# A pre-norm attention and ternary feed-forward block on one core: all 64 attention steps as one pipeline with its stages a step apart, rotary products taken from PSUM

## Chip, core and metric

The kernel runs on one core of a Trainium2 chip. The metric is device time in microseconds (us), lower is better. Its engines run side by side and meet at semaphores: PE (TensorE: matrix products, with PEld, its weight loads), DVE (VectorE), ACT (ScalarE), POOL (GpSimd), and SP, which here issues all DMAs. Each engine works through its own instructions in the order in which they were written.

## What is computed

For `x` of 1024 tokens by 256, with 16 heads of 128 and a window of 128 keys:

```python
x = x + attn(layernorm(x), wq, wk, wv, wo)
x = x + ffn(layernorm(x), w1, b1, w2, b2)
# attn: q, k, v = h@wq, h@wk, h@wv, by heads; q and k rotated (x1*cos - x2*sin, x2*cos + x1*sin)
#       scores q.k / sqrt(128) for q-128 < k <= q, softmax, times v, heads joined, @ wo
# ffn:  w1q, w2q = w rounded to -1, 0, 1 against its mean |w|;  gelu(h @ w1q.T + b1) @ w2q.T + b2
```

## The kernel before

Products that need more than one pass are made with every operand split into a high part (fp32r) and the rest: `xT_hi`/`xT_lo`, `qk_hi`/`qk_lo`, `rot_hi`/`rot_lo` and so on; three passes stand for one product.

Work goes by **steps** n = 0 to 63: four steps a head (j = n % 4, each a block of 256 tokens), heads in pairs, eight steps a pair. In the same step the projection for four steps later runs. A **chunk** m is one projected 128 by 512 block: q or k (c % 2) of one half of the tokens (c // 2), four a head.

One chunk's way: PE `project` (L351, six 512-wide passes into a bank `PR`), ACT `copy_proj` (L581, PR to `turn`), SP `swap` (L249, two DMAs that exchange the halves of the 128 partitions into `swapped`), POOL `rotate` (L1021 swapped*sin), DVE `times_cos` (L757 turn*cos), POOL `rotate` (L1024, their sum), ACT `rothi` (L586), DVE `rotlo` (L784).

One step's way: PE `scores` (L387, into a bank `SC`), DVE `merge` (L798 to L806: the two key blocks merged by a predicated copy, the row maximum, and a third instruction that scales and negates it), ACT `exps` (L592), DVE `inverse_sum` (L811), ACT `scale_probs` (L600), PE `transpose_probs` (L396, into `PT`), DVE `mask_pt` (L818, into `probsT`), PE `weigh_v` (L409, into `OT`), ACT `ot_hi` (L610), DVE `ot_lo` (L824). Once a step PE also has a filler of twelve 256-wide passes in a bank `VO`: `project_v` (L369, copied out by ACT, L606) or `project_out` (L428, added to `xres` by DVE `add_out`, L829).

Order within a step is written out by hand on each engine in its `pair_steps`. PE: transposes of n-1, project n+4, filler, then scores of n+1 and weigh_v of n-1 in either order. DVE: merge n, mask_pt n-1, rotlo of chunk n+2, inverse_sum n, times_cos of chunk n+3, add_out, ot_lo n-1. The eight projections of a pair come head by head, and so do its steps.

Ahead of the loop, x is normalised in two halves of four 128-token tiles (`tile_stats`, `moments`, `rsqrt` on POOL, `normalise` L744), transposed on PE (`transpose_x`) and split (`xt_hi`, `xt_lo`). After it the same follows for the second layer norm; then sixteen feed-forward products `h` (L526: eight 128-wide blocks f for each half of the tokens), ACT's gelu into `turn` (L708), the high part (DVE L964 or ACT L713), the rest (DVE L970 or POOL L1105), and then all eight output tiles (L542). The ternary weights are made in the last pair and behind it: of w1 one half on POOL (L1037 to L1045), one on DVE (L845, L853); of w2 the lower comparison on POOL (L1049, 128 by 2048 at once, behind `rsqrt(1, 0)`), the rest on DVE (L860, within the feed-forward stage).

Of the kernel before, what the change touches and what calls it, by code (L numbers as in the profile page):

```python
# [12 lines left out]

# [4 lines left out]
def preln_block_kernel(nc, x, wq, wk, wv, wo, w1t, b1, w2t, b2, cos_t, sin_t, in_prev, mask_t, ident, out):  # L18

# [14 lines left out]
    LAST = 8 * PAIRS - 1  # L43
    assert T == 1024 and D == 256 and F == 1024

    with ExitStack() as ctx:
# [21 lines left out]
        o_hi = sb("o_hi", [P, 2, D], F32R)  # L68
        o_lo = sb("o_lo", [P, 2, D], F32R)
        turn = [sb(f"turn{c}", [P, 512]) for c in range(4)]  # L70
        swapped = [sb(f"swapped{c}", [P, 512]) for c in range(4)]
# [4 lines left out]
        nothing = sb("nothing", [P, P])  # L76
        ident_sb = sb("ident_sb", [P, P])
        probs = [sb(f"probs{i}", [P, 2, P]) for i in range(2)]
        rowmax = sb("rowmax", [P, 2, 2])
# [24 lines left out]
        cos_product = w2_raw  # L104
# [13 lines left out]
        gelu_tmp = turn  # L118
# [15 lines left out]
        w12_in = [sem(f"w{k + 1}_in") for k in range(2)]  # L134
# [21 lines left out]
        proj_copied = sem("proj_copied")  # L156
# [7 lines left out]
        max_done = sem("max_done")  # L164
# [23 lines left out]
        glo_done = [sem("glo_dve"), sem("glo_pool")]  # L188
# [27 lines left out]
        def _(sp):  # L220
# [3 lines left out]
            def load_head(head, a):  # L224
# [321 lines left out]
        def _(act):  # L549
# [152 lines left out]
            for k in range(2 * NF):  # L702
# [11 lines left out]
                if k == 4:  # L714
                    xt_hi(1, 1)
# [431 lines left out]
```

## Time and profile before

| | us |
|---|---|
| median of 3 runs (range) | 395.04 (394.19 to 397.13) |
| profiled execution, device time | 393.5 |
| its span, first to last instruction | 391.4 |
| busy in the span: PE, DVE | 358.2 (92%), 353.3 (90%) |
| busy in the span: ACT, POOL | 241.1 (62%), 243.8 (62%) |
| mean granted TensorE clock | 0.983 |

The profiled execution lies 1.5 us below the median, and its span 2.1 us below its own device time. The share of busy time is over the whole span; an instruction that waits for a lock after it has begun counts as busy, and the ends of matrix products are modelled, so distances between starts tell more than durations on PE.

### The profile page before, as it was taken

How to read it: one execution, taken by the hardware profiler on the slowest of the kernel's cores; microseconds unless marked ns; L12 is line 12 of the kernel's file. 1: busy time of each engine (PE TensorE's matmuls, PEld its weight loads, DVE VectorE, ACT ScalarE, POOL GpSimd, SP SyncE). 2: the span in 40 equal slices, each digit the busy share in tenths (PEclk: the TensorE clock that was granted, in tenths of full speed). 3: DMA queues.
4: the chain of work that ended last, by engine and by line, in shares of the span. 5: the costliest groups of instructions: out<-in, count | busy, mean ns of one | idle time of the engine just before them, and what ended most of it. 6: DMA issues, size and time to landing. Idle time of an engine off the chain costs nothing.

```text
span 391.4 us, 7121 instructions
## 1 busy us (share of the span) xinstructions
PE 358.2 (92%) x2418; PEld 322.0 (82%) x2418; DVE 353.3 (90%) x660; ACT 241.1 (62%) x686; POOL 243.8 (62%) x186
## 2 busy tenths in 40 slices
PE   6977899999999999999999999999999988859697
PEld 5866788888888888889888988889888887757597
DVE  5978889999899989999999999989999999999971
ACT  2547878766776667666766676667667656417510
POOL 2336666666666666658665866666666548746970
PEclk9998999999999999999999999999999999969989
DMA  7863533233423342334233423342223220000002
GB/s 222 253 211 90 139 79 98 54 84 81 110 54 82 80 109 57 80 82 107 55 81 83 107 55 82 80 108 57 55 54 67 70 55 1 2 0 0 2 27 82
DMA packets 28147, 31.27 MB, mean 80 GB/s; under 512 B 3280, under 2 KB 19152, under 8 KB 28112
## 3 DMA queue, kind: packets, MB, share of 16 engines
q1 hardware_dynamic: 28112, 30.82, 30.2%
q8 instruction: 20, 0.33, 0.4%
q14 instruction: 15, 0.12, 0.1%
HBM read 12.98 MB, written 1.05 MB: 36 GB/s over the span
## 4 chain that ended last, share of the span: by engine, by line
DVE 48%; PE 21%; issue 13%; ACT 12%; POOL 2%; DMA 2%; SPq 1%; DVEq 0%; POOLq 0%
DVE gT_lo L784 10%; DVE probsT L818 6%; DVE rowmax L804 5%; ACT probs L600 5%; DVE turn L757 5%; PE VO L428 4%; PE PR L351 4%; DVE SC L801 4%; PE OT L409 4%; DVE negmax L806 3%; ACT gT_hi L610 3%; PE SC L387 3%; DVE SC L798 2%; DVE gT_lo L824 2%; ACT probs L592 2%
## 5 line engine op out<-in xcount | busy, mean ns | idle before, releaser
L1024 POOL TENSOR_TENSOR turn<-turn,swapped 128x512 f32<-128x512 f32 x60 | 78.0, 1300 | 81.9 <-DVE turn L757 81.8
L1021 POOL TENSOR_TENSOR swapped<-swapped,sin_sb 128x512 f32<-128x512 f32 x60 | 80.8, 1347 | 30.3 <-DMA swapped<-turn 29.6
L409 PE MATMUL OT<-probsT,v_sb 128*128 128x128 f32 x480 | 66.1, 279 | 5.4 <-DVE probsT L818 5.3
L592 ACT ACTIVATE probs<-SC,negmax 128x128 f32<-128x128 f32 x128 | 45.9, 363 | 36.4 <-DVE negmax L806 36.4
L409 PEld LDWEIGHTS OT<-probsT,v_sb 128*128 128x128 f32 x480 | 58.9, 191 | 10.1 <-DVE probsT L818 10.1
L784 DVE TENSOR_TENSOR gT_lo<-turn,gT_hi 128x512 fp32r<-128x512 f32 x62 | 65.9, 1063 | 0.3 <-ACT gT_hi L586 0.2
L600 ACT ACTIVATE probs<-probs,rinv 128x128 f32<-128x128 f32 x128 | 44.5, 395 | 28.4 <-DVE rinv L811 28.3
L586 ACT CAST gT_hi<-turn 128x512 fp32r<-128x512 f32 x64 | 39.7, 620 | 33.1 <-POOL turn L1024 29.8
L351 PE MATMUL PR<-xT_hi,qk_lo 128*128 128x512 f32 x128 | 56.1, 438 | 0.2 <-DVE mean_abs L835 0.2
L757 DVE TENSOR_TENSOR turn<-turn,cos_sb 128x512 f32<-128x512 f32 x61 | 49.9, 818 | 1.4 <-DMA swapped<-turn 1.3
L351 PE MATMUL PR<-xT_hi,qk_hi 128*128 128x512 f32 x128 | 51.0, 399 | 0.0
L351 PE MATMUL PR<-xT_lo,qk_hi 128*128 128x512 f32 x128 | 50.6, 395 | 0.0
L818 DVE TENSOR_TENSOR probsT<-PT,mask_sb 128x512 f32<-128x512 f32 x64 | 43.7, 683 | 0.0
L806 DVE TENSOR_SCALAR negmax<-rowmax 128x2 f32<-128x2 f32 x64 | 41.1, 642 | 2.2
L387 PE MATMUL SC<-gT_hi,gT_lo 128*128 128x256 f32 (+1 forms) x128 | 38.9, 304 | 2.0 <-DVE gT_lo L784 1.6
L824 DVE TENSOR_TENSOR gT_lo<-OT,gT_hi 128x256 fp32r<-128x256 f32 x64 | 26.8, 419 | 14.4 <-ACT gT_hi L610 13.9
L581 ACT COPY turn<-PR 128x512 f32<-128x512 f32 x64 | 37.4, 584 | 2.7 <-PE PR L351 2.6
L428 PE MATMUL VO<-o_lo,gT_hi 128*128 128x256 f32 x128 | 37.1, 289 | 1.4 <-DVE gT_lo L824 1.4
L428 PE MATMUL VO<-o_hi,gT_lo 128*128 128x256 f32 x128 | 36.5, 285 | 0.0
L428 PE MATMUL VO<-o_hi,gT_hi 128*128 128x256 f32 x128 | 36.5, 285 | 0.0
L369 PE MATMUL VO<-v_lo,xT_hi 128*128 128x256 f32 x128 | 36.2, 283 | 0.0
L369 PE MATMUL VO<-v_hi,xT_hi 128*128 128x256 f32 x128 | 36.2, 283 | 0.0
(115 smaller groups left out, 926.4 us busy)
## 6 DMA issues: line engine op xcount, KB each, us to landing
swapped<-turn SPq DMA_DIRECT2D x128, 128.0 KB, 2.3
qk_raw<-in_wq SPq DMA_DIRECT2D x16, 128.0 KB, 2.5
qk_raw<-in_wk SPq DMA_DIRECT2D x16, 128.0 KB, 2.3
v_raw<-in_wv SPq DMA_DIRECT2D x8, 256.0 KB, 2.9
o_raw<-in_wo SPq DMA_DIRECT2D x8, 256.0 KB, 4.0
xres<-in_x SPq DMA_DIRECT2D x4, 256.0 KB, 3.3
w_raw<-in_w1t SPq DMA_DIRECT2D x1, 1024.0 KB, 5.0
w_raw<-in_w2t SPq DMA_DIRECT2D x2, 512.0 KB, 3.6
```

What stands on the lines that cost most here:

```text
L351: last = mm(PR[c % 2][:], wt[:, c % 2, kd], xt[:, kd, half_of(c)], start=(n == 0), stop=(n == 3 * KD - 1))
L369: last = mm(VO[c % 2][:, i * 256:(i + 1) * 256], xt[:, kd, t * P:(t + 1) * P], wt[:, kd], start=(n == 0), stop=(n == 3 * KD - 1))
L409: last = mm(OT[:, i * P:(i + 1) * P], v_sb[:, t - 1 + b, a * HD:(a + 1) * HD], probsT[:, i, b], start=(b == b0), stop=(b == 1))
L428: last = mm(VO[c % 2][:, i * 256:(i + 1) * 256], ot[:, t * P:(t + 1) * P], wt[:, a], start=(n == 0), stop=(n == 5))
L592: nc.scalar.activation(probs[j % 2][:, i], SC[j % 2][:, i * 256 + P:(i + 1) * 256], ACT.Exp, bias=negmax[:, j % 2, i:i + 1], scale=SCALE, ...
L600: last = nc.scalar.activation(probs[j % 2][:, i], probs[j % 2][:, i], ACT.Copy, scale=rinv[:, j % 2, i:i + 1])
L757: tt(turn[c][:], turn[c][:], cos_sb[:, half_of(c)], ALU.mult).then_inc(cos_done, 1)
L784: tt(rot_lo(a, c % 2)[:, half_of(c)], turn[c][:], rot_hi(a, c % 2)[:, half_of(c)].bitcast(F32), ALU.subtract).then_inc(rotlo_done, 1)
L806: nc.vector.tensor_scalar(negmax[:, j % 2], rowmax[:, j % 2], -SCALE, None, ALU.mult).then_inc(negmax_done, 1)
L818: tt(probsT[:], PT[:, 0:256].rearrange("p (i q) -> p i q", i=2).unsqueeze(2).broadcast_to([P, 2, 2, P]), mask_sb[:].unsqueeze(1).broadcast ...
L1021: tt(swapped[c][:], swapped[c][:], sin_sb[:, half_of(c)], ALU.mult).then_inc(sin_done, 1)
L1024: tt(turn[c][:], turn[c][:], swapped[c][:], ALU.add).then_inc(rot_done, 1)
```

## The change

All four engines' `pair_steps` and the code behind them are replaced by one loop over n = 0 to 63. What it does, by parts:

- **Order in a step.** PE: scores n, transposes of n-1, project n+4, filler, weigh_v n-1. DVE: ot_lo n-2, merge n, mask_pt n-1, times_sin and times_cos of chunk n+4 around inverse_sum n, add_out. ACT: ot_hi n-2, exps n, copy_v, scale_probs n, rothi of chunk n+3, weight casts. POOL: rotlo of chunk n+2, rotate of n+3, weight remainders.
- **Rotary.** DVE multiplies the projection by sin and by cos out of PSUM (`times_sin`, `times_cos`); `copy_proj` is gone, the DMA swaps the sin product (`by_sin`, two buffers; `sin_sb` is loaded with its halves exchanged), POOL only adds. `rotlo` moves from DVE to POOL. The q products are scaled by 1/sqrt(128) on the way, so the row maximum is negated in the reduction itself and its third instruction is gone.
- **Ternary weights.** Eight pieces of 512 columns in steps 25 to 41: POOL compares below, DVE finishes. The sums of |w| move from steps 1 to 8 to steps 10 to 17, w1 and w2 are loaded in eight pieces in steps 1 to 8.
- **Order of the start.** The tables of the first half are loaded ahead of v's first weights; `copy_predicated` by `nothing` becomes an addition of `no_prev`.
- **Last pair.** Its chunks and steps (from n = 56) go by token halves: both heads' first half, then both heads' second. Its fillers are given out anew (`fills`).
- **Feed-forward.** gelu in place in PSUM, high parts from there on DVE (even) and ACT (odd), all rests on DVE; h of the first token half, its four output tiles, then the second half.

The diff, cut to its core:

```diff
+        LP = STEPS - 8
+        def step(n):
+            if n < LP:
+                return n // 4, n % 4
+            s = n - LP
+            return 2 * PAIRS - 2 + s // 2 % 2, 2 * (s // 4) + s % 2
...
+        def fills(n):
+            if n >= LP:
+                return ((("v", 4 * PAIRS - 3),), (("v", 4 * PAIRS - 2),), (("v", 4 * PAIRS - 1),),
+                        (("o", 4 * PAIRS - 8),), (("o", 4 * PAIRS - 7), ("o", 4 * PAIRS - 6)),
+                        (("o", 4 * PAIRS - 5), ("o", 4 * PAIRS - 4)), (("o", 4 * PAIRS - 3),), ())[n - LP]
+            p, s = n // 8, n % 8
+            if s == 7:
+                return (("v", 4 * p + 4),)
+            if s < 3:
+                return (("v", 4 * p + s + 1),)
+            return (("o", 4 * p + s - 7),) if p > 0 else ()
...
+            def swap(m):
+                sp.wait_ge(sin_done, m + 1)
                 for to, fr in ((0, HD // 2), (HD // 2, 0)):
...
+            load_tables(0)
             load_v(0)
...
+            def bank_free(kind, i):
+                user = before_in_bank(kind, i)
+                if user is not None:
+                    pe.wait_ge(v_copied if user[0] == "v" else wo_added, user[1] + 1)
...
+            for n in range(STEPS):
+                scores(n)
+                if n == MEANS_AT:
+                    means_of_abs()
+                if n > 0:
+                    transpose_probs(n - 1)
+                if n + 4 < CHUNKS:
+                    project(n + 4)
+                fill(n)
+                if n > 0:
+                    weigh_v(n - 1)
+            project_out(4 * PAIRS - 2)
+            transpose_probs(STEPS - 1)
             transpose_x(1, 0)
...
+            weigh_v(STEPS - 1)
+            ffn1(0)
+            ffn1(1)
+            project_out(4 * PAIRS - 1)
+            for k in range(2, NF):
+                ffn1(k)
+            ffn2(0)
+            transpose_x(1, 1)
+            ffn2(1)
+            for k in range(NF, 2 * NF):
+                ffn1(k)
+            ffn2(2)
+            ffn2(3)
...
+            for n in range(STEPS):
+                p, s = n // 8, n % 8
+                if n >= 2:
+                    ot_hi(n - 2)
+                exps(n)
+                if n > 0:
+                    for kind, i in fills(n - 1):
+                        if kind == "v":
+                            copy_v(i)
+                scale_probs(n)
+                if n + 3 < CHUNKS:
+                    rothi(n + 3)
...
+                if s == 5 and p < PAIRS - 1:
+                    qkhi(2 * p + 3)
...
+                if 10 <= n < 18:
+                    abs_sums(n - 10)
...
+            def times_table(dest, m, table):
+                c = chunk(m)[1]
+                if c % 2 == 0:
+                    return nc.vector.scalar_tensor_tensor(dest[:], PR[m % 2][:], SCALE, table[:, half_of(c)],
+                                                          ALU.mult, ALU.mult)
+                return tt(dest[:], PR[m % 2][:], table[:, half_of(c)], ALU.mult)
...
-                nc.vector.tensor_reduce(rowmax[:, j % 2], sc[:, :, 1], AX.X, ALU.max).then_inc(max_done, 1)
-                dve.wait_ge(max_done, n + 1)
-                nc.vector.tensor_scalar(negmax[:, j % 2], rowmax[:, j % 2], -SCALE, None,
-                                        ALU.mult).then_inc(negmax_done, 1)
...
+                nc.vector.tensor_reduce(negmax[:, n % 2], sc[:, :, 1], AX.X, ALU.max,
+                                        negate=True).then_inc(negmax_done, 1)
...
+            for n in range(STEPS):
+                if n >= 2:
+                    ot_lo(n - 2)
+                merge(n)
+                if n == STEPS - 1:
+                    add_out(4 * PAIRS - 3)
+                    tile_stats(1, 2)
+                    tile_stats(1, 3)
+                    moments(1, 0)
+                if n > 0:
+                    mask_pt(n - 1)
...
+                if n + 4 < CHUNKS:
+                    times_sin(n + 4)
+                inverse_sum(n)
+                if n + 4 < CHUNKS:
+                    times_cos(n + 4)
+                if 0 < n < STEPS - 1:
+                    for kind, w in fills(n - 1):
+                        if kind == "o":
+                            add_out(w)
...
             normalise(1, 0)
-            ot_lo(LAST, 1, 3)
...
+            ot_lo(STEPS - 2)
+            mask_pt(STEPS - 1)
             xt_lo(1, 0)
...
+            for n in range(STEPS - 2):
+                p, s = n // 8, n % 8
+                rotlo(n + 2)
+                if n + 3 < CHUNKS:
+                    rotate(n + 3)
...
+                if s == 6 and p < PAIRS - 1:
+                    qklo(2 * p + 3)
```

## Rows read from the trace of the kernel before

**Rows 1.** Busy time by stage: stretch, its us, engines' busy us, clock, DMA.
```profile
0.00:31.00 31.00, 24.65 (x142) 21.26 (x142) 23.35 (x52) 12.84 (x25) 10.71 (x13) 0.95 0.72 216
31.00:325.50 294.50, 281.75 (x1956) 254.68 (x1954) 276.58 (x520) 202.93 (x605) 192.66 (x148) 1.00 0.32 80
325.50:351.40 25.90, 18.04 (x122) 16.42 (x123) 24.12 (x50) 11.14 (x34) 17.36 (x9) 0.88 0.00 1
351.40:391.40 40.00, 33.73 (x202) 29.68 (x200) 29.30 (x41) 14.16 (x22) 23.06 (x17) 0.95 0.08 27
```
**Rows 2.** Timeline, DVE: mask products of steps 0 and 59 (start, us, instruction).
```profile
31.02 0.68 DVE L818 TENSOR_TENSOR probsT<-PT,mask_sb 128x512 f32<-128x512 f32 x1
...
325.52 0.68 DVE L818 TENSOR_TENSOR probsT<-PT,mask_sb 128x512 f32<-128x512 f32 x1
```
**Rows 3.** Timeline, PE: first instruction of each group in steps without a wait.
```profile
211.45 0.36 PE L387 MATMUL SC<-gT_hi,gT_lo 128*128 128x256 f32 x1
...
212.38 0.47 PE L351 MATMUL PR<-xT_hi,qk_lo 128*128 128x512 f32 x1
...
213.85 0.28 PE L369 MATMUL VO<-v_lo,xT_hi 128*128 128x256 f32 x1
...
215.29 0.28 PE L387 MATMUL SC<-gT_hi,gT_lo 128*128 128x256 f32 x1
...
219.95 1.05 PE L409 MATMUL OT<-probsT,v_sb 128*128 128x128 f32 x8
220.76 0.31 PE L387 MATMUL SC<-gT_hi,gT_lo 128*128 128x128 f32 x1
```
**Rows 4.** Timeline, DVE and POOL around one step; in brackets idle time and its releaser.
```profile
188.12 0.42 DVE L824 TENSOR_TENSOR gT_lo<-OT,gT_hi 128x256 fp32r<-128x256 f32 x1 [0.43 <-ACT gT_hi L610]
188.46 0.42 DVE L801 COPY_PREDICATED SC<-in_prev_sb,SC 128x256 f32<-128x256 int32 x1
188.91 0.42 DVE L804 TENSOR_REDUCE rowmax<-SC 128x2 f32<-128x256 f32 x1
...
189.45 0.69 DVE L818 TENSOR_TENSOR probsT<-PT,mask_sb 128x512 f32<-128x512 f32 x1
...
190.73 1.69 DVE L757 TENSOR_TENSOR turn<-turn,cos_sb 128x512 f32<-128x512 f32 x1
...
190.11 1.76 POOL L1021 TENSOR_TENSOR swapped<-swapped,sin_sb 128x512 f32<-128x512 f32 x1 [1.06 <-DMA swapped<-turn]
```
**Rows 5.** Groups by line: shapes, count, busy us, mean ns, idle before.
```profile
L784 DVE TENSOR_TENSOR gT_lo<-turn,gT_hi 128x512 fp32r<-128x512 f32 x62 | 65.9, 1063 | 0.3 <-ACT gT_hi L586 0.2
L806 DVE TENSOR_SCALAR negmax<-rowmax 128x2 f32<-128x2 f32 x64 | 41.1, 642 | 2.2
```
**Rows 6.** Timeline, ACT, one step.
```profile
185.87 0.37 ACT L592 ACTIVATE probs<-SC,negmax 128x128 f32<-128x128 f32 x1 [0.71 <-DVE negmax L806]
...
186.57 0.58 ACT L581 COPY turn<-PR 128x512 f32<-128x512 f32 x1
187.14 0.69 ACT L600 ACTIVATE probs<-probs,rinv 128x128 f32<-128x128 f32 x2
187.74 0.35 ACT L610 CAST gT_hi<-OT 128x256 fp32r<-128x256 f32 x1
...
189.09 0.62 ACT L586 CAST gT_hi<-turn 128x512 fp32r<-128x512 f32 x1 [0.51 <-POOL turn L1024]
```
**Rows 7.** Busy time by stretch, columns of rows 1, around an idle PE.
```profile
26.00:28.00 2.00, 0.00 (x0) 0.00 (x0) 2.00 (x3) 0.55 (x2) 1.86 (x2) 0.99 0.66 174
28.00:31.00 3.00, 2.80 (x8) 2.15 (x8) 2.93 (x5) 1.25 (x3) 1.75 (x2) 0.50 0.00 0
```
**Rows 8.** Timeline, DVE behind the loop: the two halves of the second normalisation.
```profile
341.51 6.50 DVE L744 TENSOR_SCALAR xnorm<-xres,mv,rstd 128x256 f32<-128x256 f32 x4
...
355.08 1.80 DVE L744 TENSOR_SCALAR xnorm<-xres,mv,rstd 128x256 f32<-128x256 f32 x4 [0.20 <-POOL rstd L1004]
```
**Rows 9.** Timeline, PE: the first product of the output stage.
```profile
371.71 0.38 PE L542 MATMUL OT<-w_sb,gT_lo 128*128 128x256 f32 x1 [3.06 <-DVE w_sb L860]
```

More of the change, by code:

```diff
@@ L918, in _ @@
+            rotate(1)
+            rotlo(0)
+            dve.wait_ge(tab_in[1], 48)
+            times_sin(2)
+            rotlo(1)
+            times_cos(2)
             dve.wait_ge(nothing_set, 1)
             dve.wait_ge(mask_in, 32)
-            pair_steps(0, True, False)
-            for pair in range(1, PAIRS - 1):
-                pair_steps(pair, False, False)
-            pair_steps(PAIRS - 1, False, True)
-            merge(LAST - 3, 0, False)
-            mask_pt(LAST - 4)
-            rotate_sin(3, CHUNKS - 1, 2 * PAIRS)
@@ L927, in _ @@
-            inverse_sum(LAST - 3, 0)
-            rotate_add(3, CHUNKS - 1, turn[0][:])
-            merge(LAST - 2, 1, False)
-            rotlo(1, 3, CHUNKS - 1)
-            ot_lo(LAST - 4, 0, 3)
-            mask_pt(LAST - 3)
-            inverse_sum(LAST - 2, 1)
-            merge(LAST - 1, 2, False)
-            ot_lo(LAST - 3, 1, 0)
-            mask_pt(LAST - 2)
-            inverse_sum(LAST - 1, 2)
-            merge(LAST, 3, False)
-            add_out(3, 4 * PAIRS - 5)
-            ternary_w1(0)
@@ L941, in _ @@
-            ot_lo(LAST - 2, 1, 1)
-            mask_pt(LAST - 1)
-            inverse_sum(LAST, 3)
-            add_out(0, 4 * PAIRS - 4)
-            tile_stats(1, 0)
-            add_out(1, 4 * PAIRS - 3)
-            ot_lo(LAST - 1, 1, 2)
-            tile_stats(1, 1)
-            moments(1, 0)
-            mask_pt(LAST)
-            ternary_w1(1)
+            nc.vector.copy_predicated(no_prev[:], in_prev_sb[:], nothing[:]).then_inc(no_prev_set, 1)
+            times_sin(3)
+            times_cos(3)
@@ L991, in _ @@
-            for t in (NT - 2, NT - 1):
-                y = PR[1][:, 0:256] if t == NT - 2 else SC[0][:, 256:512]
-                dve.wait_ge(y_done, t - NT // 2 + 2)
-                tt(final[:, t], y, xres[:, t], ALU.add).then_inc(fin_done, 1)
+            add_out(4 * PAIRS - 1)
+            tile_stats(1, 6)
+            tile_stats(1, 7)
+            moments(1, 1)
+            glo(1)
+            ghi(2)
+            glo(2)
+            normalise(1, 1)
+            glo(3)
+            for k in range(4, NF, 2):
+                ghi(k)
+                glo(k)
+                glo(k + 1)
@@ L997, in _ @@
+            xt_lo(1, 1)
+            for t in range(4):
+                finish(t)
+            for k in range(NF, 2 * NF, 2):
+                ghi(k)
+                glo(k)
+                glo(k + 1)
+            for t in range(4, NT):
+                finish(t)
         @block.gpsimd
```

931 lines of the change are left out of this document (372 added, 559 removed).

## The prediction

> **What bounds the kernel now.** I read the busy time by stage first [rows 1]. It gives four stretches: start (31.0 us), the loop from the mask product of step 0 to that of step 59 (294.5), the last steps up to the first feed-forward product (25.9), feed-forward and output (40.0). The loop holds three quarters of the time: 59 steps at 294.5 / 59 = 4.99 us [rows 2]. In it DVE is busy 276.58 of 294.50, 4.69 a step.
>
> Next PE's timeline, for what a step costs it if it never waits [rows 3]: scores and transposes 212.38 - 211.45 = 0.93, projection 1.47, filler 1.44, weigh_v 0.81: 4.65. So PE needs 0.34 a step less than it gets; it waits for what DVE and ACT hand over.
>
> Then why DVE needs 4.69 [rows 4, 5]. Its cos product took 1.69 from 190.73: POOL's product had begun at 190.11 and ended at 191.87, and DVE ended 0.55 after that. Both read two SBUF operands; the one that comes second stands until the first is through. The mask product, whose first operand lies in PSUM, has 0.69 and waits for nobody. The same loss shows in the mean of rotlo (1063 ns against some 0.68 for the same shape undisturbed) and of the tiny negmax (642 ns for two columns).
>
> Last, the end: the first normalisation takes 6.50 where the second takes 1.80 [rows 8]; beside the first stands POOL's 128 by 2048 comparison, for the lock. The output stage waits 3.06 for the ternary of w2 [rows 9]. After an idle PE the granted clock is 0.50, half of 2.4 GHz: nothing ran from 26 to 28, then 3.0 us at 0.50 [rows 7], which costs 1.5 us of full-clock work.
>
> **The loop after the change.** DVE gives up rotlo (1.06) and negmax (0.64) and gains a second rotary product; both products now read PSUM and one table, so I price them as the mask product, 0.69: at most 4.69 - 1.70 + 0.69 = 3.7 a step. For the scaled form (scalar_tensor_tensor from PSUM) the trace has no row of this shape; bounds are 0.68 (rotlo undisturbed) and 1.06 (rotlo as it was), and I take 0.69, because an operand in PSUM keeps it away from the lock. POOL has two 128x512 operations a step as before, 192.66 / 59 = 3.3 a step in all [rows 1]; rotlo costs nothing there as long as that stays under PE's 4.65. ACT loses copy_proj (0.58). PE's work is unchanged. So nobody has more than 4.65, and PE becomes the bound, if no ring of waits is longer.
>
> A rule against these products is in the Trainium skill, "VectorE: DVE Perf Modes", section "The TRN2 errata": VectorE's fixed cost is 120 cycles from PSUM against 58 from SBUF at 0.96 GHz. Worked out from that page, an estimate, each product would take 0.065 us more and the sum would come out some 2 us higher. The rows disagree: 0.69 with PSUM, about 0.68 without.
>
> The ring that matters runs through both in-order queues: ot_hi n-2, ot_lo n-2, merge n, mask_pt n-1, times_sin, inverse_sum n, scale_probs n, rothi, ot_hi n-1. From starts, where an instruction follows its predecessor 0.08 before that one's end [rows 4, 6]: 0.38 + 0.34 + 0.45 + 0.34 + 0.61 + 0.65 + 0.2 + 0.60 + 0.54 = 4.1. Every second step ACT has a weight cast behind rothi, the size of rothi: 4.6. Mean 4.4, below 4.65 but not by much. The rotary ring is looser: from the end of the copy to POOL's start is 190.11 - 187.15 = 2.96 [rows 4, 6], and rotate has until the next step's rothi; slack about 1.2.
>
> So 55 steps at 4.65 = 255.8. Steps 3 to 6 have no filler; there the ring sets 4.4, so 17.6. Together 273.4. On top:
>
> - **Step 54.** Head 15's first projection (m = 58) moves two steps forward, but `qklo(15)` stays at POOL's iteration 54, behind rotlo (to about 1.4 in the step), rotate (2.9) and itself 1.3. PE wants it at 0.93 and gets it at 4.3: 3.4 idle, and the clock falls as in [rows 7], 1.5: 4.9. Bounds 0 and 6.5.
> - **Steps 10 to 17.** Eight sums of |w| on ACT, about rothi's size, lengthen the ring to 4.7 and 5.2; 8 times 0.3 over PE's 4.65, less its slack: 2.0. Bounds 0 and 5.
> - **Weight loads** beside swaps (steps 1 to 8) and the eight ternary pieces on DVE, which has 1 us free a step: 1.0. Bounds 0 and 4. The first steps' waits: 0.4.
>
> Loop: 281.7, 12.8 less. Bounds: 271 (no stall) and 295 (a ring at 4.99).
>
> **The start.** The idle PE at 26 to 28 with its slow clock (2.0 + 1.5) goes: the rotary chain no longer waits for POOL's two products. Against it, v's weights now load behind 0.5 MB of tables, at the stage's 216 GB/s [rows 1] 2.4 us, and ACT's cast of them stands ahead of `xt_hi(0, 0)`, on which the projection waits; I take 1.6, since v landed before it was wanted. Two more DVE products stand ahead of `xt_lo(0, 1)`: 0.6. Sum -1.3; bounds -3.5 and +2.
>
> **The last steps.** Here I expect a loss. From step 60 no projection fills PE, and the fillers of one parity share a bank. In step 61 `o27` needs `add_out(25)`, which stands on DVE behind `inverse_sum(61)`: scores 0.8, their drain 0.2, merge 0.87, exps 0.70 with a hand-over 0.8, reciprocal 0.2, the addition 0.7 [rows 4, 6], the addition as long as the mask product: 3.6 into the step. PE is there at 0.93. So step 61 is 3.6 + 2 x 1.44 + 0.81 = 7.3; step 60 (`o26` behind `add_out(24)`) 3.6 + 1.44 + 0.81 = 5.9; step 62 (`o29`) 5.9. Behind scores(63) comes a chain: merge to 1.9, an addition, statistics and moments to 3.7 (the last two my estimate, 1.1), mask_pt(62) to 4.3, normalise 1.8 (no big POOL operation beside it) to 6.4, ot_lo(62) to 6.8, `o30` to 8.3, transposes to 9.5, xt_hi and xt_lo to 11.0, where the first feed-forward product starts. 5.9 + 7.3 + 5.9 + 11.0, less the 1.8 to mask_pt(59): 28.3. The three idle gaps of 2.7 to 3.5 are longer than the one before [rows 7], so the clock falls each time: 3 x 1.5 = 4.5. 32.8 against 25.9: +6.9, although the 6.50 of the normalisation is gone. Bounds +1 (clock stays, gaps half filled) and +10.
>
> **Feed-forward.** The wait for w2's ternary (3.06) and its slow clock (1.5) go; `o31` (1.44) moves into the stretch; DVE, with all rests, eight high parts and the second half's normalisation, holds PE up by some 0.5 in the first half. -2.6, so 37.4. The half-by-half order hides the second transposes behind output products. Bounds -5 and +3.
>
> **The sum.** 391.4 - 1.3 - 12.8 + 6.9 - 2.6 = 381.6 of span; 383.7 with the 2.1 around it; 385 with the 1.5 by which the median lies above the profiled execution: 2.5% faster.
>
> **Rivals.**
> - *Floor.* The stalls of steps 54 and 10 to 17, the loads and the slow clock at the end cost nothing: 385 - 4.9 - 2.0 - 1.4 - 4.5 = 372. For it: PE's queue kept its clock at 1.00 through the whole loop before, with short waits in it [rows 1]. Against: each stall above is a wait that the code has.
> - *A ring as slow as before, plus the end (slower).* If ot_hi to ot_hi takes 4.99 on average instead of 4.4, that is 0.6 more spread over its nine links, the loop gains nothing but still pays the end: 385 + 55 x (4.99 - 4.65) = 404. It decides from 4.8 on (55 x 0.15 = 8, time 393). For it: two hand-overs between ACT and DVE and one from PE per turn, and DVE's sin waits for PE's projection inside it. Against: DVE and ACT both have over 0.9 free.
> - *No change to speak of.* Half of the loop's gain is lost (steps near 4.8) and the end loses as priced: 385 + 8 = 393. For it: PE waits in almost every step now, and steps of 4.65 stand in single places only.
>
> **Chances.** The likeliest case (380 to 391) 0.50; floor 0.22; no change 0.17; the slow ring 0.11. About 1% is what a measurement of this kernel can tell from no change: faster than 391.1 counts as faster, up to 399 as the same. So faster 0.71, same 0.18, slower 0.11. The range goes from 371 (floor) to 397: it takes in the case of no change and leaves out the slow ring and the tail below the floor.
>
> **What would show it.** Right: mask products 4.65 apart in steps 18 to 53 and PE without a wait there; DVE under 75% busy in the loop, the two products at 0.69 each without a spread; POOL no longer stretched beyond 1.3. One gap on PE of about 3.4 in step 54, ended by `qk_lo`. Gaps of 2.7 in steps 61 and 62 ended by `xres`, with the clock at 0.50 behind them. The second normalisation's first half at 1.8, no wait for w2 ahead of the output products. Wrong: steps of 4.8 or more with PE waiting for `probsT` or `probs` (the ring), products out of PSUM near 1 us, or a clock at 1.00 through the last steps (then nearer to 372).

## The result and the profile after

The changed kernel takes 381.43 us (median of 4 runs, 380.84 to 381.72); the kernel before, beside it, 395.81 (394.19 to 397.13). The ratio is 0.9637, 95% interval 0.9595 to 0.9679: 3.6% faster. The profiled execution took 381.72 us, its span is 379.7 against 391.4. 385 was predicted, in a range of 371 to 397. Ratios, here and below, are taken from runs in the fast state alone; a run more than 1.5% above the fastest of its kernel is left out of them, which concerns one execution of run 1 and one of run 8.

Busy time over the span of the changed kernel (us, share, instructions):

```profile
PE 348.8 (92%) x2410; PEld 322.2 (85%) x2410; DVE 265.8 (70%) x607; ACT 207.6 (55%) x626; POOL 223.9 (59%) x182
```

DVE went from 353.3 to 265.8. Busy time by stage, cut at the same events and with the columns of [rows 1]:

```profile
0.00:30.07 30.07, 22.58 (x126) 20.14 (x127) 21.30 (x53) 8.94 (x18) 9.73 (x14) 0.94 0.62 168
30.07:307.96 277.89, 269.71 (x1938) 251.33 (x1937) 204.16 (x465) 172.01 (x549) 203.11 (x157) 0.99 0.36 90
307.96:341.73 33.77, 22.72 (x139) 21.43 (x138) 15.55 (x41) 10.68 (x33) 7.26 (x8) 0.80 0.00 1
341.73:379.70 37.97, 33.80 (x212) 29.31 (x212) 24.81 (x51) 15.98 (x26) 3.84 (x5) 1.00 0.08 28
```

The loop is 16.6 shorter than in [rows 1] and PE is busy in 97% of it. The last steps became 7.9 longer: there PE works 22.72 of 33.77 us, and its clock was 0.80. The start gained 0.9, feed-forward and output 2.0. Together 11.7, the difference of the spans.

In steps 18 to 53 the timeline of PE shows a single wait, 0.24 us in step 20. Below is the chain that ended last (start, us, engine, bank, line); shown is the start of the filler in five steps in a row.

```profile
184.40 1.44 PE VO L391 x12
189.05 1.43 PE VO L408 x12
193.66 1.42 PE VO L408 x12
198.30 1.43 PE VO L408 x12
202.71 1.43 PE VO L408 x12
```

The distances are 4.65, 4.61, 4.64 and 4.41 (PE's own step; the mask products, on DVE, lie 4.3 to 4.8 apart by turns). The short one belongs to a head's first block, which has fewer key blocks to score and to weigh. From the mask product of step 18 (114.94) to that of step 53 (275.61) a step takes 160.67 / 35 = 4.59. In the kernel before, the same 35 steps take 4.95 each.

DVE's and POOL's share of it, groups by line of the changed kernel (columns of [rows 5]):

```profile
L700 DVE SCALAR_TENSOR_TENSOR by_sin<-PR,sin_sb 128x512 f32<-128x512 f32 x32 | 21.9, 684 | 5.2 <-PE PR L376 4.3 <-POOL turn L912 0.9
L700 DVE SCALAR_TENSOR_TENSOR turn<-PR,cos_sb 128x512 f32<-128x512 f32 x32 | 21.5, 671 | 0.0
L723 DVE TENSOR_TENSOR gT_lo<-turn,gT_hi 128x512 fp32r<-128x512 f32 x2 | 1.4, 684 | 0.0
L917 POOL TENSOR_TENSOR gT_lo<-turn,gT_hi 128x512 fp32r<-128x512 f32 x62 | 81.9, 1321 | 54.2 <-ACT gT_hi L575 53.9
```

The products out of PSUM take 0.67 to 0.68, where the cos product took 1.69 [rows 4]. rotlo on POOL takes 1.32.

PE's idle time behind that stretch, timeline of the changed kernel (start, us, instruction; in brackets the idle time and its releaser): step 54, then all rows from step 60 to the first feed-forward product.

```profile
277.79 0.58 PE L376 MATMUL PR<-xT_hi,qk_lo 128*128 128x512 f32 x1 [3.16 <-POOL qk_lo L899]
...
309.82 0.35 PE L408 MATMUL VO<-o_lo,gT_hi 128*128 128x256 f32 x1 [1.42 <-DVE xres L761]
315.79 0.55 PE L408 MATMUL VO<-o_lo,gT_hi 128*128 128x256 f32 x1 [2.50 <-DVE xres L761]
324.66 0.36 PE L408 MATMUL VO<-o_lo,gT_hi 128*128 128x256 f32 x1 [2.50 <-DVE xres L761]
332.95 2.08 PE L451 MATMUL OT<-probsT,v_sb 128*128 128x128 f32 x8 [3.23 <-DVE probsT L748]
335.95 0.58 PE L408 MATMUL VO<-o_lo,gT_hi 128*128 128x256 f32 x1 [0.92 <-DVE gT_lo L755]
341.73 0.48 PE L479 MATMUL PR<-xT_lo,w_sb 128*128 128x512 f32 x1 [0.48 <-DVE xT_lo L694]
```

The sum of the gaps from 309 on is 11.05 us. Busy time there, columns of [rows 1]:

```profile
310.00:325.00 15.00, 9.99 (x71) 9.58 (x71) 6.16 (x14) 4.07 (x15) 1.41 (x2) 0.89 0.00 1
325.00:340.00 15.00, 10.85 (x57) 10.31 (x56) 7.08 (x22) 3.53 (x9) 3.82 (x5) 0.66 0.01 2
```

### The profile page after: what moved, and what is told of

The parts are those of the page before. It is cut to its first block, busy times and chain, and to the rows that moved or that the text cites. A ratio compares the mean times of both kernels' runs of the same rounds, so it can differ in the third digit from the quotient of the medians.

```text
span 379.7 us, 6922 instructions
## 1 busy us (share of the span) xinstructions
PE 348.8 (92%) x2410; PEld 322.2 (85%) x2410; DVE 265.8 (70%) x607; ACT 207.6 (55%) x626; POOL 223.9 (59%) x182
## 4 chain that ended last, share of the span: by engine, by line
PE 61%; DVE 14%; ACT 12%; DMA 4%; SPq 3%; issue 2%; POOL 1%; DVEq 0%
PE PR L376 16%; PE OT L451 10%; PE VO L408 10%; PE VO L391 8%; PE SC L426 8%; DMA swapped<-by_sin 3%; PE PT L437 3%; ACT probs L587 2%; DVE gT_lo L755 2%; ACT probs L580 2%; ACT gT_hi L575 2%; PE VO L498 2%; DVE probsT L748 2%; DVE SC L734 1%; DMA v_raw<-in_wv 1%
## 5 line engine op out<-in xcount | busy, mean ns | idle before, releaser
L917 POOL TENSOR_TENSOR gT_lo<-turn,gT_hi 128x512 fp32r<-128x512 f32 x62 | 81.9, 1321 | 54.2 <-ACT gT_hi L575 53.9
L912 POOL TENSOR_TENSOR turn<-turn,swapped 128x512 f32<-128x512 f32 x62 | 80.2, 1293 | 32.4 <-DMA swapped<-by_sin 32.3
L451 PEld LDWEIGHTS OT<-probsT,v_sb 128*128 128x128 f32 x480 | 60.6, 196 | 10.9 <-DVE probsT L748 10.8
L408 PE MATMUL VO<-o_lo,gT_hi 128*128 128x256 f32 x128 | 38.1, 298 | 7.4 <-DVE xres L761 6.4
L575 ACT CAST gT_hi<-turn 128x512 fp32r<-128x512 f32 x64 | 38.7, 605 | 9.1 <-POOL turn L912 7.4
L426 PE MATMUL SC<-gT_hi,gT_lo 128*128 128x256 f32 (+1 forms) x128 | 41.5, 324 | 1.2 <-DVE gT_lo L723 1.2
L426 PE MATMUL SC<-gT_lo,gT_hi 128*128 128x256 f32 (+1 forms) x128 | 36.3, 283 | 0.0
L391 PE MATMUL VO<-v_hi,xT_lo 128*128 128x256 f32 x128 | 36.1, 282 | 0.0
L426 PE MATMUL SC<-gT_hi 128*128 128x256 f32 (+1 forms) x128 | 36.1, 282 | 0.0
L408 PEld LDWEIGHTS VO<-o_lo,gT_hi 128*128 128x128 f32 x128 | 25.6, 200 | 9.7 <-issue 7.0
```

The source lines that it names most:

```text
L391: last = mm(VO[v % 2][:, i * 256:(i + 1) * 256], xt[:, kd, t * P:(t + 1) * P], wt[:, kd], start=(n == 0), stop=(n == 3 * KD - 1))
L408: last = mm(VO[w % 2][:, i * 256:(i + 1) * 256], ot[:, t * P:(t + 1) * P], wt[:, a], start=(n == 0), stop=(n == 5))
L426: last = mm(SC[n % 2][:, o0:(i + 1) * 256], q[:, t * P:(t + 1) * P], k[:, k0 * P:(t + 1) * P], start=(p_ == 0), stop=(p_ == 2))
L451: last = mm(OT[:, i * P:(i + 1) * P], v_sb[:, t - 1 + b, a * HD:(a + 1) * HD], probsT[:, i, b], start=(b == b0), stop=(b == 1))
L575: copy(rot_hi(head, c % 2)[:, half_of(c)], turn[m % 4][:]).then_inc(rothi_done, 1)
L912: tt(turn[m % 4][:], turn[m % 4][:], swapped[m % 2][:], ALU.add).then_inc(rot_done, 1)
```

## The experiments

All start from the changed kernel unless said otherwise; its own median is 381.43. Ratios are to the kernel before on the same chip. The changed kernel was not run again beside the experiments, and the kernel before took 394.6 to 396.6 beside them, against 395.81 beside the changed kernel; so a difference of about 1 us from 381.43 tells nothing by itself.

The theory: PE's own work is the bound in the loop (4.59 a step), the ring of ot_hi to ot_hi stands just below it (4.3), and what is left over is a handful of stalls, each with one cause. The rival: the loop is held by the ring or by a lock after all, and PE is only filled up by chance.

### 1. Head 15's weights a step earlier

```diff
-                if s == 5 and p < PAIRS - 1:
+                if s == (4 if p == PAIRS - 2 else 5) and p < PAIRS - 1:
                     qkhi(2 * p + 3)
...
-                if s == 6 and p < PAIRS - 1:
+                if s == (5 if p == PAIRS - 2 else 6) and p < PAIRS - 1:
                     qklo(2 * p + 3)
```

> Theory (the wait of PE for qk_lo in step 54, 3.16 us idle and the slow clock behind it, lies on the path): with head 15's split one step earlier step 54 takes 4.6 instead of 9.28, the kernel 4.7 less than the changed kernel's 381.4: 376.7 (375.5 to 378). Rival (the pipeline has slack that swallows such a gap, or the next wait takes its place): 380.5 to 381.5.

374.74 us (373.22, 373.31, 376.17 and 379.61), ratio 0.949 [0.9427, 0.9553]: 6.7 less, where 4.7 were expected. The profile is of the run of 373.31. In it step 54 gave just the expected, 4.63 instead of 9.28. The largest part beyond that comes from a place that wasn't touched: steps 61 and 62 took 7.38 and 7.85 instead of 8.87 and 9.40, 3.0 less. PE's idle time and busy time there, in this kernel:

```profile
310.14 0.35 PE L408 MATMUL VO<-o_lo,gT_hi 128*128 128x256 f32 x1 [2.50 <-DVE xres L761]
317.52 0.36 PE L408 MATMUL VO<-o_lo,gT_hi 128*128 128x256 f32 x1 [2.50 <-DVE xres L761]
```
```profile
305.00:320.00 15.00, 10.00 (x84) 9.58 (x84) 7.02 (x16) 4.31 (x15) 2.41 (x2) 1.00 0.00 0
320.00:335.00 15.00, 10.82 (x53) 9.92 (x52) 8.37 (x23) 5.04 (x13) 3.81 (x5) 0.66 0.01 2
```

The two gaps of 2.50 are the same to the hundredth, yet the clock stayed at 1.00 behind both, where it fell behind both in the changed kernel. Busy time just behind the gap of step 61, the changed kernel and then this one:

```profile
316.00:319.00 3.00, 3.00 (x15) 3.00 (x16) 0.24 (x1) 0.00 (x0) 0.00 (x0) 0.50 0.00 0
310.30:313.70 3.40, 3.40 (x31) 3.40 (x31) 0.29 (x1) 0.00 (x0) 0.00 (x0) 1.00 0.00 0
```

So one and the same gap cost 1.5 us more in the one kernel than in the other; why, no run here shows. Behind the third gap (3.23 us in the changed kernel, 3.26 here) the clock fell in both, and it stayed down longer here, 10.2 us against 6.8. What the cure itself takes away is the 4.65 of step 54; what the times show beyond it differs by up to 6.4 from run to run.

### 2. The additions of the last steps at the head of their step

```diff
             for n in range(STEPS):
+                if n >= STEPS - 4:
+                    for kind, w in fills(n - 1):
+                        add_out(w)
                 if n >= 2:
                     ot_lo(n - 2)
...
-                if 0 < n < STEPS - 1:
+                if 0 < n < STEPS - 4:
                     for kind, w in fills(n - 1):
```

> Theory (fillers of the last steps stand behind add_out, which is queued on DVE behind the reciprocal): with add_out at the head of steps 60 to 63 the waits of 1.42, 2.50 and 2.50 on PE go and the clock stays up in those steps; the distance from the first score product of step 60 to the first feed-forward product falls from 35.9 to 26 to 28, the kernel to 372 to 374. Rival (the chain scores, softmax, transposes sets those steps; the fillers only fill it): gain under 3, 378.5 or more.

371.01 us (369.86 to 371.88), ratio 0.9395 [0.936, 0.943]: 10.4 less, a little more than the 7.4 to 9.4 expected. The mask products of steps 59 to 63 now stand 4.71, 4.29, 4.61 and 6.80 apart, before 5.97, 8.87, 9.40 and 7.15. PE's three waits for `xres` are gone; the next one, behind scores(63), is the largest that stays in that stretch (two of 0.92 and 0.49 follow it):

```profile
322.42 1.75 PE L451 MATMUL OT<-probsT,v_sb 128*128 128x128 f32 x8 [2.53 <-DVE probsT L748]
```

### 3. The gaps left, the clock held

The waits of steps 61 to 63 stay, but PE multiplies constants into a free bank while it waits.

```diff
+                if n in (STEPS - 3, STEPS - 2):
+                    pe.wait_ge(cos_done, CHUNKS)
+                    keep_warm(PR[0], 10)
                 fill(n)
+                if n == STEPS - 1:
+                    keep_warm(PR[0], 13)
                 if n > 0:
                     weigh_v(n - 1)
```

> The waits of steps 61 to 63 stay, but PE multiplies constants into a free bank while it waits. Theory (the slow clock behind those gaps costs by itself): granted clock 1.00 up to the feed-forward stage, 3 to 4.5 less: 377 to 378.5. Rival (what PE does slowly there is hidden behind ACT and DVE): 381 to 382.

376.36 us (374.87 to 377.78), ratio 0.9532 [0.949, 0.9574]: 5.1 less by the medians and 4.2 by the ratios, where 3 to 4.4 was expected. From the mask product of step 59 to the first feed-forward product it took 28.43 in the profile, against 33.77. Busy time in the last steps of this kernel:

```profile
310.00:325.00 15.00, 13.76 (x115) 13.47 (x116) 7.23 (x17) 4.95 (x17) 2.28 (x2) 1.00 0.01 2
325.00:340.00 15.00, 13.20 (x99) 11.65 (x98) 9.93 (x28) 6.14 (x14) 3.84 (x5) 1.00 0.00 1
```

The clock is 1.00 where it was 0.89 and 0.66, and steps 61 to 63 take 7.41, 7.85 and 4.96, where they took 8.87, 9.40 and 7.15: the gaps of the code, without the clock. So about 5 us of what the last steps lose is the half clock behind the gaps, and the rest the gaps themselves.

### 4. ACT's cast of v's weights behind the first split of x

```diff
             qkhi(0)
-            vhi(0)
             xt_hi(0, 0)
             qkhi(1)
+            vhi(0)
```

> The cast of v's first weights is moved behind the casts of x on ACT. Theory (it holds up xt_hi by some 2.5 at the start, 12.16 against 9.49 before the change, of which 1.6 reach the end): first scores at 22 instead of 23.58, 379.8 (379 to 380.5). Rival (the start is bound by tables and DMA swaps): 381 to 382.

379.57 us (377.39 to 380.29), ratio 0.9604 [0.9561, 0.9647]: 1.9 less, where 1.6 was expected; but the interval overlaps that of the changed kernel (0.9595 to 0.9679), so the times alone don't show the gain. Timeline of ACT, the changed kernel and then this one:

```profile
11.64 0.62 ACT L564 CAST v_hi<-v_raw 128x512 fp32r<-128x512 f32 x1 [5.25 <-DMA v_raw<-in_wv]
12.16 1.07 ACT L551 CAST xT_hi<-SC 128x512 fp32r<-128x512 f32 x2
```
```profile
9.32 1.07 ACT L551 CAST xT_hi<-SC 128x512 fp32r<-128x512 f32 x2 [3.01 <-PE SC L349]
```

x was split 2.8 us later than it could have been, because v's weights are loaded behind the tables and their cast stands ahead in ACT's queue. The first scores start 3.0 earlier (20.60 against 23.58, where 22 was expected), and of that 1.3 is left at the mask product of step 53 (274.29 against 275.61). Behind it the two profiles can't be compared: with the same gap of 3.16 in step 54 that step took 10.39 here and 9.28 there, and step 62 took 7.85 here and 9.40 there.

### 5. Fillers without their middle pass

```diff
-                        for xt, wt in ((xT_hi, v_lo), (xT_lo, v_hi), (xT_hi, v_hi)):
+                        for xt, wt in ((xT_hi, v_lo), (xT_hi, v_hi)):
...
-                        for ot, wt in ((oT_hi(head), o_lo[p % 2]), (oT_lo(head), o_hi[p % 2]), (oT_hi(head), o_hi[p % 2])):
+                        for ot, wt in ((oT_hi(head), o_lo[p % 2]), (oT_hi(head), o_hi[p % 2])):
```

> The fillers (project_v, project_out) leave out their middle pass, 8 instead of 12 products a step, 0.47 less for PE; everything else is as in the changed kernel. Theory (PE is the bound at 4.59 a step, and the next is the ring through ACT and DVE, 4.3 on average as the steps without a filler show: 4.03 and 4.57 by turns): steps of 4.3, the kernel 11 to 16 less than 381.4: 366 to 370. If PE alone counted: steps of 4.12, 354 to 358. Rival (the ring is the bound already): 379 to 382.

370.95 us (369.91 to 371.99), ratio 0.9361 [0.9261, 0.9461]. PE is the bound: with a third of the filler gone, 0.48 a step, the steps 43 to 53 became 4.02 to 4.61 by turns, 4.3 on average. PE alone would have allowed 4.59 - 0.48 = 4.1; 4.02 and 4.61 are the ring, without and with a weight cast on ACT. The total lies 1 us above the range of the theory, probably because steps 24 to 42, with the ternary pieces on DVE and POOL, took 4.4 on average (4.02 to 4.86), and step 54 was 9.88.

### 6. rotlo back on DVE

```diff
                 if n == MEANS_AT:
                     thresholds()
+                if n + 2 < CHUNKS:
+                    rotlo(n + 2)
                 if n + 4 < CHUNKS:
                     times_sin(n + 4)
```

(taken out of POOL's loop)

> The rest of the rotated block goes back to DVE, behind the mask product; products stay in PSUM. Theory (the move matters: 0.6 more in the ring, plus waits for POOL's lock since it has two SBUF operands): mean rotlo 0.9 to 1.1, steps of 4.9 to 5.1, 396 to 410. Rival (DVE is 77% busy, so 0.7 more of 4.59 fits): 380 to 384.

435.16 us (433.42 to 436.9), ratio 1.0982 [1.0843, 1.1121]: far slower than expected, and slower than the kernel before. The direction was right, the size much too small. Group by line, then DVE's and POOL's timeline in this kernel:

```profile
L723 DVE TENSOR_TENSOR gT_lo<-turn,gT_hi 128x512 fp32r<-128x512 f32 x64 | 70.0, 1094 | 1.5 <-ACT gT_hi L575 1.5
```
```profile
199.04 0.68 DVE L748 TENSOR_TENSOR probsT<-PT,mask_sb 128x512 f32<-128x512 f32 x1
199.64 1.24 DVE L723 TENSOR_TENSOR gT_lo<-turn,gT_hi 128x512 fp32r<-128x512 f32 x1
200.79 0.68 DVE L702 TENSOR_TENSOR by_sin<-PR,sin_sb 128x512 f32<-128x512 f32 x1
201.40 0.15 DVE L742 RECIPROCAL rinv<-rowsum 128x2 f32<-128x2 f32 x1
```
```profile
199.03 1.29 POOL L914 TENSOR_TENSOR turn<-turn,swapped 128x512 f32<-128x512 f32 x1 [2.42 <-DMA swapped<-by_sin]
```

rotlo takes 1.09 on average, much as in [rows 5]; at 199.64 it stands until POOL's sum is through (199.03 + 1.29). It lies between the mask product and the reciprocal, so all of it is in the ring: 4.3 + 1.09 - 0.08 = 5.3. Measured were 5.48 a step from 18 to 53. DVE's free time, behind the cos product, takes in none of it. The expectation went up to steps of 5.1 only; the 0.38 above that, in 55 steps, is 21 of the 25 us by which it was left.

### 7 and 8. The copy out of PSUM put back, first unread, then read

Run 7 has ACT copy the projection to SBUF as the kernel before did; DVE waits for the copy but still reads PSUM. Run 8 reads the copy, for the q products as for the k products.

```diff
+            def copy_proj(m):
+                act.wait_ge(proj_done, m + 1)
...
+                copy(raw_p[m % 2][:], PR[m % 2][:]).then_inc(proj_copied, 1)
...
                 exps(n)
+                if n + 4 < CHUNKS:
+                    copy_proj(n + 4)
...
-                dve.wait_ge(proj_done, m + 1)
+                dve.wait_ge(proj_copied, m + 1)
...
-                return tt(dest[:], PR[m % 2][:], table[:, half_of(c)], ALU.mult)
+                return tt(dest[:], raw_p[m % 2][:], table[:, half_of(c)], ALU.mult)    # run 8
```

> ACT copies each projection to SBUF again, DVE waits for the copy but multiplies out of PSUM; nobody reads the copy. Theory (0.5 to 0.6 more in the ring): steps of 4.8 to 5.0, 392 to 405. Rival (ACT has the time, 55% busy): 381 to 384.

> As the run before, but DVE multiplies the copy in SBUF. Theory (two SBUF operands against POOL's additions and remainders: the second to start stands): mean sin and cos products 0.9 to 1.2 instead of 0.68, POOL's stretched above 1.3, 15 to 30 more than the run before. Rival (SBUF or PSUM is the same to DVE, only ACT's copy counts): within 2 of the run before.

Run 7: 423.6 us (423.57 to 423.64), ratio 1.069 [1.06, 1.078], again well above what was expected. Run 8: 433.5 in its profiled execution and 441.53 in its other run; the first is 9.9 more than run 7's 423.57, where 15 to 30 more were expected. With one run on its side, the 9.9 has no interval, and it adds up two things. Loop and last steps of run 7, then of run 8 (columns of [rows 1]):

```profile
31.24:348.35 317.11, 288.42 (x1940) 255.12 (x1939) 206.47 (x464) 197.88 (x607) 202.10 (x156) 0.99 0.31 78
348.35:383.80 35.45, 23.99 (x134) 22.90 (x135) 15.63 (x41) 10.65 (x33) 7.26 (x8) 0.76 0.00 1
32.32:363.91 331.59, 285.83 (x1936) 252.56 (x1934) 228.13 (x466) 198.16 (x607) 205.83 (x155) 0.99 0.30 74
363.91:393.75 29.84, 18.31 (x134) 17.19 (x135) 15.35 (x41) 10.75 (x33) 7.59 (x8) 0.94 0.00 1
```

The loop became 14.5 longer by the reading. The last steps became 5.6 shorter, with a clock of 0.94 instead of 0.76: nearly the same gaps on PE (2.42, 2.50, 2.50 and 3.26 against 2.40, 2.48, 2.49 and 3.22), with fewer falls of the clock behind them. Groups by line of run 7, then of run 8:

```profile
L717 DVE TENSOR_TENSOR by_sin<-PR,sin_sb 128x512 f32<-128x512 f32 x32 | 22.1, 691 | 24.2 <-ACT raw_p L579 24.2
L715 DVE SCALAR_TENSOR_TENSOR by_sin<-PR,sin_sb 128x512 f32<-128x512 f32 x32 | 22.1, 691 | 28.1 <-ACT raw_p L579 28.1
```
```profile
L715 DVE SCALAR_TENSOR_TENSOR by_sin<-raw_p,sin_sb 128x512 f32<-128x512 f32 x32 | 34.5, 1078 | 28.1 <-ACT raw_p L579 28.1
L717 DVE TENSOR_TENSOR by_sin<-raw_p,sin_sb 128x512 f32<-128x512 f32 x32 | 25.4, 794 | 22.6 <-ACT raw_p L579 22.6
```

The copy is 0.58 of work on an engine that has it to spare, and costs 0.62 a step (5.21 against 4.59 in steps 18 to 53): it stands behind exps in ACT's queue, the sin product waits for it 52.3 / 64 = 0.82 a step, and the sin product is in the ring: 4.3 + 0.82 = 5.1. Reading it adds what the lock adds: the same product takes 0.69 from PSUM and 0.79 to 1.08 from SBUF. The Trainium skill, "SBUF — State Buffer", section "Who interferes with whom", says that a VectorE instruction with two SBUF inputs contends with a GpSimd instruction that reads SBUF, and that one with at most one SBUF input, outside VectorE's two-port modes, doesn't. These two runs agree: 0.69 with one such input, 0.79 to 1.08 with two. So copy, lock and rotlo are three prices: the copy or rotlo alone, put back at these places in the queues, takes more than the whole gain, and the lock on the products another 14.5 in the loop. Other places in the queues were not tried.

### 9 to 11. The cures put together

Run 9 has the edits of runs 1 and 2. Run 10 adds run 4's and moves the eight sums of |w| from steps 10 to 17 to the even steps 10 to 24; the thresholds and the ternary pieces follow eight steps later than before. Run 11 adds a new order behind scores(63), whose core is:

```diff
-                if 10 <= n < 18:
-                    abs_sums(n - 10)
+                if 10 <= n < 26 and n % 2 == 0:
+                    abs_sums((n - 10) // 2)
```
```diff
             # PE behind the loop (run 11)
-            project_out(4 * PAIRS - 2)
             transpose_probs(STEPS - 1)
-            transpose_x(1, 0)
+            project_out(4 * PAIRS - 2)
             weigh_v(STEPS - 1)
-            ffn1(0)
-            ffn1(1)
+            transpose_x(1, 0)
             project_out(4 * PAIRS - 1)
             # DVE behind merge(63) (run 11)
+            # mask_pt(62), times and inverse_sum(63), then:
             tile_stats(1, 2)
             tile_stats(1, 3)
             moments(1, 0)
-            normalise(1, 0)
             ot_lo(STEPS - 2)
             mask_pt(STEPS - 1)
+            normalise(1, 0)
```

> The edits of the first two runs together: head 15's weights split a step earlier, and the additions of steps 60 to 63 at the head of their step. Theory: the stall of step 54 and those of steps 60 to 62 are separate places, and the part of the first edit's 6.7 us that lay in steps 61 and 62 (8.87 to 7.38 and 9.40 to 7.85: 3.0) is already in the second's 10.4. So 381.4 - 4.7 - 10.4 = 366.3, 365 to 368: step 54 at 4.6, mask products 59 to 62 at 4.7, 4.3, 4.6, 6.8. Rival, both gains add in full: 364.3. Rival, a wait later in the chain takes one of them back: 369 or more.

> Besides, ACT's cast of v's first weights behind xt_hi(0, 0), and the eight sums of |w| moved to the even steps 10 to 24, where ACT has no weight cast beside them (the thresholds then follow in step 28, the pieces from step 33). Theory: 366.3 less 1.8 (the cast alone) and less 1 to 2.7 (steps 10 to 17 were 4.93 against 4.59): 362 to 363.5, with steps 10 to 25 at 4.6. Rival: the sums cost the ring the same wherever they stand, or their time comes back in the pieces of w2, closer to the end: 364.5, steps 10 to 24 at 4.75.

> Besides, the order behind scores(63) is changed: DVE's mask products of steps 62 and 63 ahead of the normalisation, PE's transposes of step 63 ahead of the output product of token tile 30, the output product of tile 31 ahead of the first feed-forward product. Theory: PE's wait of 2.5 us for probsT behind scores(63), with the half clock that follows it, is caused by the statistics and moments ahead of mask_pt(62) on DVE: 1.5 to 4 us less, 359 to 362. Rival: the chain to the first feed-forward product (normalisation, transposes, xT_lo) ends last and becomes longer by the mask products moved ahead of it: 363 or more.

| | us, median (range) | ratio to before |
|---|---|---|
| run 9 | 365.55 (364.61 to 369.14) | 0.9261 [0.9212, 0.931] |
| run 10 | 361.5 (360.56 to 361.87) | 0.9145 [0.9128, 0.9163] |
| run 11 | 357.92 (357.11 to 358.9) | 0.9053 [0.9028, 0.9078] |

Run 9 comes out at 365.55, within what the theory gave (365 to 368): step 54 took 4.63, steps 60 to 62 4.92, 4.04 and 4.61. In run 10 steps 10 to 17 took 4.64, 4.61, 4.63, 4.54 and so on, where they had been 4.64 and 5.2 by turns: a sum of |w| lengthens the ring by 0.6, which is too much only in the steps where ACT has a weight cast as well. From the mask product of step 10 to that of step 52 it took 192.29 us, against 194.78 in the changed kernel and 194.24 in run 9: 2.0 to 2.5 less. With the 1.3 to 1.9 of run 4 that makes 3.3 to 4.4; 4.1 were measured. Run 11 took 3.6 off, near the upper end of what was expected. PE's idle time behind scores(63), in full, and its busy time from the mask product of step 59 to the first feed-forward product:

```profile
311.76 1.16 PE L451 MATMUL OT<-probsT,v_sb 128*128 128x128 f32 x8 [1.38 <-DVE probsT L746]
...
313.84 0.39 PE L408 MATMUL VO<-o_lo,gT_hi 128*128 128x256 f32 x1 [0.47 <-DVE gT_lo L753]
```
```profile
298.59:318.86 20.27, 18.36 (x150) 17.30 (x150) 16.33 (x43) 10.74 (x33) 7.34 (x8) 1.00 0.00 1
```

The stretch takes 20.27 where the changed kernel took 33.77 and the kernel before 25.9 [rows 1], with the clock at 1.00 throughout. It now holds the output product of tile 31, as in the kernel before; the changed kernel has that product behind the stretch. Run 11 is the fastest kernel here, 9.5% below the kernel before.

### 12. The last pair by heads

Run 11's kernel, with the last pair's chunks and steps by heads as in all other pairs. The last fillers then move one step later.

```diff
-        LP = STEPS - 8
+        LP = STEPS
...
-                        (("o", 4 * PAIRS - 5), ("o", 4 * PAIRS - 4)), (("o", 4 * PAIRS - 3),), ())[n - LP]
+                        (("o", 4 * PAIRS - 5),), (("o", 4 * PAIRS - 4),), (("o", 4 * PAIRS - 3),))[n - STEPS + 8]
```

> The kernel of the run before, but with the last pair's chunks and steps by heads as in the other pairs, instead of by token halves. The output products of token tiles 28 and 29 then can't start before the second head's steps and move one step later, so that two of DVE's statistics and one addition come behind scores(63). Theory: the order by halves is worth what these three take on DVE ahead of the normalisation, 0.65 + 0.65, and the gap that this opens on PE, with no more than one fall of its clock (1.5): 1 to 3 us slower, 359 to 361. Rival, the order by halves gives nothing, since the steps 61 and 62 become as much shorter as the end becomes longer: 357 to 359. Rival, it is what makes the end of the new kernel possible at all: 362 or more.

358.6 us (358.19 to 359.97), ratio 0.9083 [0.9048, 0.9119], against 0.9053 [0.9028, 0.9078]: the intervals overlap. The rival holds: the order by token halves gives 0.3%, and by the two intervals anything from nothing to some 0.7%. What the two profiles differ by in the loop, 3.1, lies in steps 20 to 28, whose code is the same. Steps 61 to 63 took 3.28, 3.52 and 3.88 against 4.64, 3.47 and 2.68, and the stretch from the mask product of step 59 to the first feed-forward product 20.34 against 20.27. In the changed kernel it is that order that brought head 15's projection forward, and with it the stall of step 54.

## Why the prediction was right

| term of the sum | predicted | measured |
|---|---|---|
| start | -1.3 | -0.9 |
| loop | -12.8 | -16.6 |
| last steps | +6.9 | +7.9 |
| feed-forward and output | -2.6 | -2.0 |
| span | 381.6 | 379.7 |
| from the span to device time | +2.1 | +2.0 |
| from the profiled execution to the median | +1.5 | -0.3 |
| median | 385 | 381.43 |

Of the 3.6 us by which the median came out lower, 1.9 lie in the span and 1.8 in the distance from the profiled execution to the median. That distance depends only on which run was profiled, and the prediction took it over from the kernel before.

**PE becomes the bound.** Right. It hardly waits in steps 18 to 53, and run 5 shows it from the other side. The size was off by 0.06 a step: 4.65 was put together from a step with eight passes of weigh_v, and every fourth step costs 4.41. The 46 steps other than 3 to 6, 10 to 17 and 54 took 212.0; 46 x 4.65 with the 1.4 for loads and first steps is 215.3. These 3.3 are nearly all of the loop's miss of 3.8.

**The products at 0.69.** Right: 0.67 to 0.69, also for the scaled form, for which the trace of before had no row. The rule of the Trainium skill ("VectorE: DVE Perf Modes", section "The TRN2 errata") by which PSUM would cost 0.065 more per product is not borne out: 0.671 and 0.684 from PSUM, 0.684 for the two rotlo on DVE, with both operands in SBUF. For the 2 us that it would have added to the sum the prediction gives no working. DVE is busy in 204.16 of 277.89, 73% (under 75% was said). POOL's rotlo at 1.32 is a little above the 1.3.

**The ring at 4.1 and 4.6.** Right, and it could be seen where PE leaves room: steps 3 to 6, without a filler, took 4.61, 4.03, 4.54 and 4.03; run 5 gave the same pair. The margin to PE is 0.3, and runs 6 and 7 show how thin that is: with 0.8 to 1.0 more on the ring the kernel is slower than before. The slow ring was a rival with a chance of 0.11; its mechanism is real, and this kernel only just stays clear of it.

**Step 54.** Right in cause and size: 9.28 against 4.65 + 4.9. `qk_lo` ended at 277.74, 4.3 behind the step's start, as worked out. Run 1 takes just this away. By run 12 the order that made it necessary wasn't worth it.

**Steps 10 to 17.** 39.45 against 8 x 4.65 + 2.0 = 39.2. Run 10 shows that it was the sums of |w| on ACT: in other steps they cost next to nothing.

**Weight loads and ternary pieces.** 1.0 was put down; steps 24 to 41 show none of it (4.3 to 4.8 by turns, as the steps behind them). What there was instead stood in two places that the sum hadn't named: step 20 took 5.53, since DVE's second threshold, two columns, took 1.27 ahead of the reciprocal, beside a POOL operation of 1.28 (PE waited only 0.24 of it); and step 1 took 6.69, where 0.4 had been put down for all first steps.

**The start.** Right in sign and nearly in size. The share of v's weights, 1.6 in the sum, was 1.3 in the profile of run 4 and 1.9 in its median.

**The last steps.** The waits were placed rightly, and each by its cause (`add_out` behind `inverse_sum`, bank of one parity); run 2 and run 11 remove them one after the other. Scores to scores, steps 60 to 62 took 6.30, 8.87 and 6.97, where 5.9, 7.3 and 5.9 were worked out ahead of the clock. The clock was put down with 3 x 1.5 = 4.5; run 3 measures 5.1. That each of the gaps costs its 1.5 is not so: run 1 has two of 2.50 that cost nothing, run 4 one. That the clock fell behind all three in the changed kernel did not follow from [rows 7], so with this term the size was in part luck. In the chain behind scores(63) 4.3 and the 1.8 of the normalisation make 6.1 and not 6.4; 0.3 of it has no source. The normalisation's first half took 1.38 (1.8 was said), and no POOL operation runs beside it:

```profile
333.45 1.38 DVE L686 TENSOR_SCALAR xnorm<-xres,mv,rstd 128x256 f32<-128x256 f32 x4 [0.48 <-POOL rstd L894]
```

**Feed-forward.** 38.0 against 37.4. No wait for w2's ternary is left, as said; where the other 0.6 is, no experiment asked.

The floor (372) took the stalls of steps 54 and 10 to 17, the loads and the slow clock at the end as costing nothing. Runs 9 and 10, which remove stalls by edits, the waits for `add_out` among them, pass it (365.55, 361.5). As a forecast for this kernel it was wrong, because each stall that the code held was there.

## What to carry to other kernels

When the busiest engine is relieved, price the next two bounds: the sum of work on the engine that comes next, and the longest ring through the in-order queues, from starts of instructions. An engine's free time helps only outside that ring: 0.6 us of copy on an engine busy 55% of the time cost 42 us here. After a change of the steady loop, go through the places where the pattern breaks (the last pair, the last steps, the once-only sums); here they held 23 us, more than the loop had gained.

## What was not expected of the hardware

- Gaps of the same length in the same place on PE were not always followed by a lower clock. Behind the two gaps of 2.50 us in steps 61 and 62 the granted clock fell to 0.50 both times in the changed kernel, neither time in run 1, and only the first time in run 4. Below is the stretch behind the second gap, the changed kernel and then run 4. What decides it stays open, since a trace was kept of one run of each kernel only.

```profile
326.00:329.00 3.00, 3.00 (x16) 3.00 (x16) 0.26 (x1) 0.37 (x1) 0.00 (x0) 0.50 0.00 0
325.00:328.00 3.00, 3.00 (x26) 2.78 (x25) 1.23 (x4) 0.37 (x1) 0.00 (x0) 1.00 0.00 0
```

- Multiplying constants through the gaps of 2.5 to 3.2 us kept the clock at 1.00 and gained 5.1 us by the medians (run 3), although it gave PE more work.
- DVE's product of two SBUF operands, 0.69 us alone, took 0.75 to 1.09 beside POOL, by place and form (runs 6 and 8); POOL's own operations beside it were stretched too, the ternary comparison to 1.95 us on average in run 6, against 1.57 in the changed kernel.
